# A context summed in two parts, and unread products on TensorE between mixer and experts

## What was changed

The key maximum and the context are formed in two parts: groups 0 to 3 with their own maximum, and the last group with the maximum over all. The first part is copied out of PSUM, multiplied by exp(first maximum - full maximum), and added to the second. The last group's normalization, transposes and key products move from the end of a layer into the next key stage. The fp16 rounding of the exponential (EH) moves from VectorE to ScalarE. In the tail the rows are scattered as fp32 and split in two only after the experts' transposes, and the routing arithmetic has fewer steps. TensorE gets products of zeros with a width of 256 that nobody reads: 32 and 12 around the tail's graph products, 45 before the first expert.

```diff
+    IDLE = (32, 12, 45)
-        ROW = ZB[0:P, :].rearrange("p (t n) -> p t n", t=T)
+        ROW = ZB[0:P, :].bitcast(f32).rearrange("p (t n) -> p t n", t=T)
...
             def kv(l, t, b):                       # ScalarE
...
                 act.wait_ge(ctx_mm, n + 1)
+                act.wait_ge(exp_done, n + 1)
+                act.activation(EH[:, b, :], EF[:, b, :], ACT.Copy, scale=ES).then_inc(ehk_done, 1)
                 act.activation(VH[:, b, :, 0:128], halves(PA[b][0:P, D:2 * D]), ACT.Copy, scale=1.0 / WS).then_inc(vh_done, 1)
...
             def kv(l, t, b):                       # VectorE
-                dve.tensor_scalar(EH[:, b, :], EF[:, b, :], ES, None, ALU.mult).then_inc(d_kv, 1)
-                dve.wait_ge(d_kv, n + 1)
+                dve.wait_ge(ehk_done, n + 1)
...
+            def first_part(l):
+                dve.wait_ge(ctx_end, l * 2 + 1)
+                for h in range(KD):
+                    ins = dve.tensor_copy(C1[:, h, :], PC[h][:, 0:129])
+                ins.then_inc(c1_done, 1)
...
             def mid(l):
-                    ins = dve.reciprocal(RS[:, h:h + 1], PC[h][:, 128:129])
+                    ins = dve.scalar_tensor_tensor(C1[:, h, :], C1[:, h, :], FADE[:, h:h + 1], PC[h][:, 0:129], ALU.mult, ALU.add)
...
             def keys(l):                           # VectorE
-                head(l)
...
+                z1_stats(G - 1, l * G - 1)
                 for t in range(T):
                     kv(l, t, t % 2)
...
+                    if t in ZS2_AT:
+                        z1(G - 1, ZS2_AT.index(t))
+                    if t in ZL2_AT:
+                        z1_low(G - 1, T + (l * G - 1) * TG, ZL2_AT.index(t))
+                    if t in KM2_AT:
+                        km(G - 1, l * G + G - 1, KM2_AT.index(t), PT)
+                    if t == KM2_AT[-1]:
+                        head(l, 1)
+                    if t == NT1:
+                        first_part(l)
...
-                z1_stats(G - 1, l * G + G - 1)     # end of a layer
-                for j in range(TG):
-                    z1(G - 1, j)
-                for j in range(TG):
-                    z1_low(G - 1, T + (l * G + G - 1) * TG, j)
-                for u in range(2 * KD):
-                    km(G - 1, (l + 1) * G + G - 1, u)
...
             def route(g):
-                cf(dve.tensor_copy(lg, lg_out(g)))
...
-                dve.tensor_tensor(ROW[:, c, D:2 * D], (ZN, ZN2)[g % 2][:, :, :], ROW[:, c, 0:D], ALU.subtract).then_inc(row_done, 1)
...
+            def idle_products(n):
+                for _ in range(n):
+                    pe.matmul(PH[1][:, 0:256], ZR[:, 0:128], ZR[:, 0:256], start=True, stop=True)
...
             gn(1)
+            idle_products(IDLE[0])
             zf_t(0)
             logits(0)
             for g in range(1, G):
+                idle_products(IDLE[1])
                 if g + 1 < G:
                     gn(g + 1)
+                idle_products(IDLE[0])
                 zf_t(g)
                 positions(g - 1)
                 logits(g)
...
             pe.wait_ge(ebias_done, 1)
+            idle_products(IDLE[2])
             rows_t(0, 0)
```

More of the change, by code:

```diff
@@ L65, in build @@
     TAB_AT = 2
-    KQ_AT = range(6, 16, 2)
-    KX_AT = 15
+    NT1 = T - TG
+    ZS2_AT = range(1, 1 + TG)
+    ZT2_AT = range(3, 3 + TG)
+    ZL2_AT = range(4, 4 + TG)
+    KM2_AT = range(9, 9 + 2 * KD)
+    KR2_AT = KM2_AT[-1] + 1
+    KQ_AT = range(7, 17, 2)
+    KX_AT = 16
     KN_AT = range(17, 17 + TG)
@@ L165, in build @@
         ONE = sb("ONE", [128, 2, 128], f16)
-        ZR = sb("ZR", [128, 512], f16)
+        ZR = sb("ZR", [128, 256], f16)
         ID = sb("ID", [128, 128], f32)
@@ L170, in build @@
         KM = sb("KM", [128, KD, 2 * G], f32)
-        KX = sb("KX", [128, KD], f32)
-        KR = sb("KR", [128, D], f16)
+        KX = sb("KX", [128, 2, KD], f32)
+        KXH = sb("KXH", [128, 2, KD], f16)
+        KXD = sb("KXD", [128, KD], f32)
+        FADE = sb("FADE", [128, KD], f32)
+        KR = [sb(f"KR{n}", [128, D], f16) for n in range(2)]
         VH = sb("VH", [P, 2, KD, 130], f16)
@@ L208, in build @@
         EHI2 = Z2B[:, 2 * EW:4 * EW].rearrange("p (n b) -> p n b", b=2)
+        C1 = HLB[:, 2 * CHUNK * 2 * D:2 * CHUNK * 2 * D + 2 * KD * 129].bitcast(f32).rearrange("p (k n) -> p k n", k=KD)
         TH = HLB[0:P, 0:2 * CHUNK * 2 * D].rearrange("p (b j n) -> p b j n", b=2, j=CHUNK)
@@ L269, in build @@
         EB1 = MIS[:, 0:EX * NF]
-        BS = QTB[0:CT_, 0:NCT * RW].rearrange("p (j n) -> p j n", j=NCT)
+        BS = QTB[0:CT_, :].bitcast(f32)[:, 0:NCT * RW // 2].rearrange("p (j n) -> p j n", j=NCT)
         BTH = Z2B[:, 0:KD * CP].rearrange("p (k n) -> p k n", k=KD)
@@ L362, in build @@
         xr_sum = sem("xr_sum")
-        row_hi = sem("row_hi")
         row_done = sem("row_done")
@@ L429, in build @@
         d_ln2 = sem("d_ln2")
-        d_kv = sem("d_kv")
+        ehk_done = sem("ehk_done")
+        c1_done = sem("c1_done")
         d_mid = sem("d_mid")
+        d_kx = sem("d_kx")
         d_q = sem("d_q")
@@ L574, in _ @@
             step(pool.memset(RB[:, :, :], 0.0))
-            step(pool.memset(KR[:, :], 0.0))
+            for b in KR:
+                step(pool.memset(b[:, :], 0.0))
             step(pool.memset(GBR[:, :], 0.0))
@@ L646, in _ @@
             pool.wait_ge(xr_sum, G)
-            pool.iota(ROW[:, :, RW - 2:RW].bitcast(f32), [[P, T], [0, 1]], base=-N, channel_multiplier=1,
+            pool.iota(ROW[:, :, D + 1:D + 2], [[P, T], [0, 1]], base=-N, channel_multiplier=1,
                       allow_small_or_imprecise_dtypes=True).then_inc(tok_done, 1)
@@ L653, in _ @@
                     pool.wait_ge(route_done, t // TG + 1)
-                    pool.wait_ge(row_done, 2 * (t // TG + 1))
+                    pool.wait_ge(row_done, t // TG + 1)
                 pool.indirect_dma_start(out=BUF, out_offset=bass.IndirectOffsetOnAxis(ap=SIX[:, t:t + 1], axis=0),
@@ L718, in z1_hi, with head @@
                                ACT.Copy).then_inc(t1_hi, 1)
-            def head(l):
-                act.wait_ge(kr_mm, l + 1)
-                act.activation(KR[0:1, :], PT[0][0:1, 0:D], ACT.Copy, scale=-1.0).then_inc(kr_done, 1)
+            def head(l, part):
+                act.wait_ge(kr_mm, l * 2 + part + 1)
+                act.activation(KR[part][0:1, :], PT[0][0:1, 0:D], ACT.Copy, scale=-1.0).then_inc(kr_done, 1)
+                if part == 1:
+                    act.wait_ge(kx_done, l * 3 + 3)
+                    act.activation(FADE[:, :], KXD[:, :], ACT.Exp, scale=SCALE / WS).then_inc(kr_done, 1)
             def kv(l, t, b):
@@ L776, in body @@
                 unit(it, 2 * NF)
+                if last and not final:
+                    head(l + 1, 0)
                 for j in range(TG * (not last)):
@@ L815, in _ @@
                         z1_hi(g, g * TG, j)
-            head(0)
+            head(0, 0)
+            head(0, 1)
             for t in range(T):
@@ L838, in keys @@
                         split(l, t)
+                    if t in ZT2_AT:
+                        z1_hi(G - 1, T + (l * G - 1) * TG, ZT2_AT.index(t))
+                    if t == KR2_AT:
+                        head(l, 1)
                     if t == KX_AT:
@@ L853, in layer @@
                 body(l, G - 1, l * G + G - 1, final, last=True, ahead=False)
-                for j in range(TG * (not final)):
-                    z1_hi(G - 1, T + (l * G + G - 1) * TG, j)
             with act.Fori(0, L - 1) as l:
@@ L875, in _ @@
                     gate_exp(g - 1)
-                act.activation(ROW[:, g * TG:(g + 1) * TG, 0:D], (ZN, ZN2)[g % 2][:, :, :], ACT.Copy).then_inc(row_hi, 1)
             gate_exp(G - 1)
@@ L891, in high2, with rows_high @@
                 act.activation((W2H, W2ZH)[e % 2][:, f, :], SE2[e % 2][:, f, :], ACT.Copy, scale=WS).then_inc(e2_hi, 1)
-            def rows_high(e):
-                act.wait_ge(et_mm, e * 2 + 1)
-                act.activation(BTH, PT[0][:, :].bitcast(f16)[:, 0:KD * CP].rearrange("p (k n) -> p k n", k=KD), ACT.Copy).then_inc(bt_hi, 1)
+            def rows_high(e, k):
+                act.wait_ge(et_mm, e * 2 + k + 1)
+                act.activation(BTH[:, k, :], PT[k][:, 0:CP], ACT.Copy).then_inc(bt_hi, 1)
             def hidden_high(e, f):
@@ L918, in expert @@
                     act.activation(YV[:, j, :], PA[j % 2][0:CT_, 0:D], ACT.Copy, scale=PW[:, ds(e * NCT + j, 1)]).then_inc(ey_read, 1)
-                    if j == 0 and not last:
-                        rows_high(e + 1)
+                    if j < KD and not last:
+                        rows_high(e + 1, j)
                     if j + 1 < NCT and not last:
@@ L927, in _ @@
                 high2(0, c)
-            rows_high(0)
+            for k in range(KD):
+                rows_high(0, k)
             for e in range(EX):
@@ L953, in _ @@
             LN = NEWTON + 2
-            TAIL = G * (2 + LN + 16)
+            TAIL = G * (2 + LN + 11)
```

(148 more changed lines are left out.)

5 lines of the change are left out of this document (removed).

## The program it belongs to

```python
for i in range(4):                                   # mixer
    h = layernorm(x, ln1_g[i], ln1_b[i])
    q = softmax(split(h @ Wq[i]) * scale, axis=-1)   # over the 32 entries of a head
    k = softmax(split(h @ Wk[i]) * scale, axis=-2)   # over all 3125 tokens
    v = split(h @ Wv[i])
    context = einsum('bhnd,bhne->bhde', k, v)
    x = x + merge(einsum('bhnd,bhde->bhne', q, context)) @ Wo[i] + bo[i]
    h = layernorm(x, ln2_g[i], ln2_b[i])
    x = x + gelu(h @ W1[i] + b1[i]) @ W2[i] + b2[i]
x = x0 + leaky_relu(gnn) + x                         # graph layer and mixer
z = layernorm(x)
idx = argmax(softmax(z @ gate_w + gate_b)); pos = cumsum(one_hot)[idx] - 1
buf[idx, pos] = z                                    # at most C rows an expert
y = (relu(buf @ w1 + b1) @ w2 + b2)[idx, pos] * prob * kept
return x + y
```

## Where the time went without the edit

| what | value |
|---|---|
| median of three runs | 1739.8 us (1736.71 to 1740.25) |
| profiled execution: its time / its span | 1736.9 us / 1735.2 us |
| granted TensorE clock, mean | 0.931 |
| TensorE (PE) busy | 1458.6 us, 84% |
| VectorE (DVE) busy | 1250.5 us, 72% |
| ScalarE (ACT) busy | 768.8 us, 44% |
| chain that ended last | PE 54%, DVE 18%, issue 9%, ACT 6% |

### Its profile

How to read it: one execution, slowest core, us unless ns; L and a number is a source line. 1 busy time by engine, 2 the same in 40 slices (tenths; PEclk the granted TensorE clock), 3 DMA queues, 4 the chain that set the end, 5 groups by cost and what they waited for, 6 DMA issues and landing times.

```text
span 1735.2 us, 35967 instructions
## 1 busy us (share of the span) xinstructions
PE 1458.6 (84%) x11885; PEld 1171.4 (68%) x11885; DVE 1250.5 (72%) x3806; ACT 768.8 (44%) x1706; POOL 672.7 (39%) x816
## 2 busy tenths in 40 slices
PE   4876689899797998997889899887999897569995
PEld 3654467787665776785668787655888776447764
DVE  7468778777676787875868787677777759847774
ACT  6554454344342445542344344343444422247763
POOL 2000254355500444452014445500455522438987
PEclk9999889999999998998989999989999997579998
DMA  5002331122210111122101212300123431464541
GB/s 133 1 25 59 93 116 56 50 61 62 86 39 13 50 56 50 56 62 61 51 11 56 60 55 62 92 10 1 56 62 93 106 49 49 121 182 112 148 111 27
DMA packets 70824, 114.68 MB, mean 66 GB/s; under 512 B 20291, under 2 KB 50823, under 8 KB 70649
## 3 DMA queue, kind: packets, MB, share of 16 engines
q0 software_dynamic: 33936, 68.55, 14.4%
q1 hardware_dynamic: 36712, 43.97, 8.8%
HBM read 97.25 MB, written 17.78 MB: 66 GB/s over the span
## 4 chain that ended last, share of the span: by engine, by line
PE 54%; DVE 18%; issue 9%; ACT 6%; DVEq 1%; DMA 0%; POOL 0%; POOLq 0%; ACTq 0%; SPq 0%
PE PA L1611 25%; PE PH L1611 16%; PE PC L1891 3%; ACT HFB L764 2%; DVE HLB L1564 2%; PE PC L1710 1%; DVE ZN L973 1%; PE PT L1770 1%; DVE HLB L1146 1%; PE PT L1749 1%; PE PT L1681 1%; ACT HHB L761 1%; ACT HFB L906 1%; PE PA L1760 1%; PE PA L1671 1%
## 5 line engine op out<-in xcount | busy, mean ns | idle before, releaser
L628 POOL DMA_INDIRECT GB<-node_table,IB x400 | 395.4, 989 | 91.3 <-issue 74.8
L1611 PE MATMUL PH<-Z2B,W1H 128*128 128x250 f16 (+2 forms) x1536 | 355.5, 320 | 26.3 <-DVE Z2B L1137 16.6
L626 POOL TENSOR_TENSOR PPAD<-PPAD 128x1 f32<-128x1 f32 x200 | 46.3, 232 | 646.3 <-PE PC L1891 636.4
L1611 PE MATMUL PA<-W2H,HHB 128*125 128x256 f16 (+1 forms) x928 | 253.5, 273 | 1.0
L1611 PE MATMUL PA<-W2H,HLB 128*125 128x256 f16 (+1 forms) x928 | 252.9, 273 | 0.0
L1611 PE MATMUL PA<-W2L,HHB 128*125 128x256 f16 (+1 forms) x928 | 252.9, 273 | 0.0
L1611 PE MATMUL PH<-Z2B,W1L 128*128 128x375 f16 (+2 forms) x768 | 245.3, 319 | 0.0
L1611 PEld LDWEIGHTS PH<-Z2B,W1H 128*128 128x128 f16 x1536 | 144.0, 100 | 118.1 <-issue 32.7
L761 ACT ACTIVATE HHB<-PH,B1C 128x375 f16<-128x375 f32 (+1 forms) x320 | 167.6, 524 | 79.0 <-PE PH L1611 77.3
L750 ACT ACTIVATE Z2B<-PT 128x250 f16<-128x250 f32 x100 | 34.3, 379 | 367.3 <-PE PT L1770 367.1
L1146 DVE TENSOR_TENSOR HLB<-HFB,HHB 128x375 f16<-128x375 f32 (+1 forms) x320 | 150.9, 481 | 26.6 <-ACT HFB L764 26.1
(11 more groups left out here) (309 smaller groups left out, 3471.6 us busy)
## 6 DMA issues: line engine op xcount, KB each, us to landing
AB<-in_L_ffn_w SPq DMA_DIRECT2D x8, 1024.0 KB, 9.5
ZB<-in_L_ffn_w SPq DMA_DIRECT2D x8, 1024.0 KB, 8.8
GB<-node_table,IB POOLq DMA_INDIRECT x400
SW<-in_L_mix_W SPq DMA_DIRECT2D x4, 1024.0 KB, 7.1
HHB<-in_L_mix_W SPq DMA_DIRECT2D x4, 1024.0 KB, 5.9
dispatched<-OH POOLq DMA_DIRECT2D x16, 249.9 KB, 5.7
QTB<-dispatched SPq DMA_DIRECT2D x8, 451.5 KB
X<-in_x SPq DMA_DIRECT2D x5, 560.0 KB
```

Of the source, the lines that this page charges most:

```text
L626: pool.tensor_tensor(PPAD[:, 2 + q:3 + q], PPAD[:, 0:1], PPAD[:, 1:2], ALU.add)
L628: pool.indirect_dma_start(out=GB[:, s, i, :], out_offset=None, in_=TAB, in_offset=bass.IndirectOffsetOnAxis(ap=IB[:, 2 * q + i:2 * q + i + ...
L1611: ins = pe.matmul(o, st(a, c), mv(b, c), start=(start and n == 0), stop=(stop and n == 3 * k - 1), **kw)
```

## A guess before measuring

The prediction saw TensorE waiting at the three seams and in the tail before the experts. From 1739.8 us it took 24 for seams, added 5 for EH and took 11 for the tail: 1710 us, range 1686 to 1736.

## On the chip

Run time went down by 1.2%.

The changed kernel took 1717.84 us, the median of three runs (1713.21 to 1721.32), against 1739.8 us: a ratio of 0.9877 with a 95% interval of 0.9835 to 0.9918. The profiled execution took 1717.84 us, its span is 1715.8 us.

What follows compares the result with a forecast made beforehand.

Steps and rivals of the forecast that it cites:

- The seams: Three stretches between mixer layers: splitting the context was to save 8 us each, 24 us for three.
- 12.8 us gross: Per seam: 8.2 us of TensorE idle time and 4.6 us of slow-clock work were to go.
- 5 back: Per seam: 5 us returned for statistics, transposes, key products and rescaling, moved into a stage where VectorE is nearly full.
- EH on ScalarE: Key stages: each tile's chain grows by up to 0.4 us; 5 us charged over 100 tiles, as VectorE often sets the pace.
- The rival of the prediction: ScalarE's longer chain exposed in every tile, 40 us instead of 5: 1745 us; chance of slower 0.08.
- The tail: After the last layer: fewer VectorE steps, earlier logits and a warm first expert were to save 11 us.
- VectorE's shorter routing: Tail: dropped row subtraction and small steps, about 2.5 us a group, 12 for five; 6 kept beside the unread products.
- The last group's logits: Tail: the last group's 3.39-us wait for logits at a slow clock was to shrink by 3 us.
- The first expert: Start of the experts: it began at a clock of 0.50; a warm engine was to be worth 2 us.

## Looking back

### Why the prediction hit the time and missed its cause

The forecast was 1710 us, faster, with a range of 1686 to 1736; 1717.8 us was measured, for 1739.8 before. The direction and the range held. The reasons held in part, and that the sum came out near the forecast is luck: a gain of 20.1 us that no term stood for made up for a tail that brought nothing and a cost at the end of each layer.

Some words first. A layer of the mixer has a key stage (from its first exponential of keys to its last) and a body (from its first gelu to its last residual); the seam is what lies between a body and the next key stage, and the tail all that follows the last layer. Groups and layers are counted from 0. On VectorE groups 1 and 2 of a body are two passes of a loop, the group loop.

**The main cause.** The kernel is faster because VectorE's group loop came to lie at another place in its program, not by what the change was argued to do. Before, VectorE stood 4.58 us at the jump back from group 1 to group 2 of layer 1, with packets of instructions on the move. After, the same place has 0.24 us and none of that queue's packets. The old kernel with that loop placed 256 instructions behind its new place lost 20.1 us in three bodies (226.3 to 219.6 us each); the changed kernel with the loop 18 instructions later went from 1717.8 to 1731.5 us. The eight kernels that were run agree: where 779 instructions (four kernels) or 1035 (one) stand ahead of the loop, the jump back in layers 0 to 2 cost at most 0.27 us; with 789 it cost 4.5 to 4.6 us, and with 797 (two kernels) 2.8 to 3.0.
**With the loop alike, the change is worth little or nothing.** Of the 19.4 us between the two spans the loop gives 20.1; everything else adds up to +0.7 us. The kernel before without the loop wait, less the 17.7 us that its added instructions took at the start, has a span of 1715.9 us by this estimate, and the changed kernel 1715.8. With the wait in both, the changed kernel took 1731.5 us for 1737.9, but its waits were also shorter, 2.8 to 3.0 us for 4.5 to 4.6.

**The seams, forecast at 24 us net: right for what the step counted, its terms not.** It gave 12.8 us gross and 5 back, 8 a seam. The seams fell from 17.94 to 1.76 us, 16.2 each, and each later key stage grew by 8.2: 8 net. Both terms were too small, by 3.4 and 3.2 us, so that the difference came out right is luck too. With the moved normalization left out the key stages were 55.9 us instead of 61.2, so that work does lie on the path; the other 2.9 us were not divided further. What the step left out is the end of a layer: the first part's maximum is transposed ahead of the output products, TensorE waits 1.95 us for it and then works at a clock of 0.69 in that window. VectorE waits 5.23 us for the first output product there, for 1.36 without the change. Against bodies of 219.6 us without the loop wait, the changed ones take 223.4: 3.7 us a layer, 11.2 in all. No run moved that transpose alone; that it makes the 3.7 us is read from the trace.

**EH on ScalarE, forecast at 5 us spread over all tiles: near in size, wrong in place.** EH is the fp16 rounding of the exponential. At a like place of the loop the kernel with EH on VectorE took 1724.2 us and that with EH on ScalarE 1731.5, 7.3 more. The first key stage grew from 81.8 to 87.4 us with the change; with EH back on VectorE it took 82.9, and the later ones moved by 0.6 on average. In that first stage ScalarE also builds the graph table, which may be why; no run tested it. The rival of the prediction, 40 us from a longer chain in every tile, is refuted by the later stages.

**The tail, forecast at -11 us: wrong, it took 2.9 us more.** It took 320.9 us for 318.0; the same tail took 318.8 to 320.9 us in four kernels, and the old one 318.0 to 318.7 in three, so it is no shorter at best. Three terms failed, and one was left out. VectorE's shorter routing was to be worth 12 us, 6 of them kept beside the unread products. Without these products the last routing ended 90.3 us into the tail for 95.9 before, 5.6 us earlier. The experts' part behind it, put at nothing in the sum, became 2.5 us longer (224.6 for 222.1 us; its cause was not traced), so the tail was 314.9 us, 3.1 below before. With the products the tail was 318.8 to 320.9 in the four kernels: they took 4 to 6 us, more than the other edits gave. The last group's logits were to come 3 us earlier; VectorE waits 3.60 us for them, for 3.39 before. The first expert was to start warm; the 45 products ran from 1498.85 us for 6.79 us, the rows came at 1510.78 us, and its window has a clock of 0.50. The products did raise the clock in the tail (0.90 on average for 0.85 before, by the windows of the two kernels), but 32 of them, 3.66 us, stand in TensorE's order ahead of transposes that were ready, and ScalarE and VectorE wait behind these.

The step that no sentence of the prediction had is the loop. Its row was in the trace before: VectorE idle for 14.3 us in five "issue" waits (waits for nothing that the profile shows) ahead of one tiny instruction.

### What to carry to other kernels

Before a gain is put down to an edit, look whether stages changed that the edit did not touch; a wait on "issue" at a loop's first instruction, with packets of instructions beside it, can depend on where the loop lies in the program, as it did here. A few instructions ahead of the loop, which do nothing, are a cheap control: 18 of them moved this kernel by 13.7 us, where the whole change had seemed to give 22. Filler products ahead of work that is ready delay it: 32 of them took 3.66 us here, and no run here shows a place where they paid.

### What the runs showed of the hardware that was not expected

- The place of a loop in VectorE's program decided whether its jump back cost 4.58 us (kernel before), 2.8 to 3.0 us (changed kernel, loop 18 instructions later) or 0.24 us (changed kernel). One such wait cost a body more than its own length, since TensorE fell idle for 5.84 us and then ran at a granted clock of 0.50 (668 to 674 us): from the first gelu of group 2 to that of group 3 the kernel before took 53.9 us, the changed one 47.5.
- In the kernel before, 246 added increments of a semaphore at VectorE's start put the first exponential off by 17.7 us, 72 ns each (17.7 us / 246).
- Rounding 125x256 elements to fp16 took 0.42 us on ScalarE and 0.29 us on VectorE.
- After 6.79 us of filler products and 5.14 us of idleness, TensorE's next work began at a granted clock of 0.50 (1510 to 1515 us): the full clock did not last to the first expert.
